# Index stage of the batch two ahead issued around the router chain; queries and keys assembled from the PSUM bank

**Profile.** The page is one execution under the profiler, slowest core; times in us unless marked ns, Lnnn a source line. Parts: engine busy times, 40 slices in busy tenths (PEclk is TensorE's granted clock), DMA queues, the critical chain, the costliest instruction groups (busy, mean ns, idle before and its releaser), DMA issues.

```text
span 1630.3 us, 21261 instructions
## 1 busy us (share of the span) xinstructions
PE 1382.2 (85%) x7248; PEld 928.8 (57%) x7248; DVE 1217.3 (75%) x2637; ACT 857.8 (53%) x1486; POOL 463.6 (28%) x358
## 2 busy tenths in 40 slices
PE   3458888898988988888889888876599999999997
PEld 2335565564565465465556455444477677776765
DVE  4968878878878978887887886424667967887775
ACT  3224764583583574475475475346255455555553
POOL 4000050050050041032023014005344544554554
PEclk8569999999999999999989999888699999999999
DMA  4000000000000000000000002000000000000000
GB/s 143 10 4 14 8 7 15 1 14 8 8 14 8 8 14 4 11 14 1 15 14 1 14 8 108 14 1 17 1 1 8 7 1 7 7 1 8 7 7 7
DMA packets 14955, 22.77 MB, mean 14 GB/s; under 512 B 7040, under 2 KB 7808, under 8 KB 14208
## 3 DMA queue, kind: packets, MB, share of 16 engines
q1 hardware_dynamic: 14848, 21.43, 4.5%
HBM read 10.66 MB, written 2.10 MB: 8 GB/s over the span
## 4 chain that ended last, share of the span: by engine, by line
PE 42%; DVE 37%; ACT 6%; issue 6%; POOL 4%; DMA 3%; SPq 2%; POOLq 0%; DVEq 0%; ACTq 0%
DVE nm L789 6%; DVE sc_sb L772 5%; DVE m L770 5%; PE S L1192 4%; PE S L1099 4%; PE S L1101 4%; PE S L1100 4%; PE S L1193 3%; DVE sc_sb L758 3%; PE V L1099 3%; PE S L1222 3%; PE S L1223 2%; PE V L1101 2%; PE V L1100 2%; POOL h_lo L385 2%
## 5 line engine op out<-in xcount | busy, mean ns | idle before, releaser
L412 POOL TENSOR_TENSOR h_lo<-hs_sb,h_hi 128x512 fp32r<-128x512 f32 x168 | 219.5, 1307 | 238.4 <-ACT h_hi L622 238.0
L489 ACT ACTIVATE scratch<-S 128x1024 f32<-128x1024 f32 (+3 forms) x256 | 174.6, 702 | 198.0 <-PE S L1223 194.9
L789 DVE TENSOR_REDUCE nm<-S 128x2 f32<-128x256 f32 (+3 forms) x256 | 201.6, 820 | 59.7 <-PE S L1193 58.0
L385 POOL TENSOR_TENSOR h_lo<-scratch,h_hi 128x512 fp32r<-128x512 f32 x128 | 169.1, 1331 | 137.5 <-ACT scratch L532 134.7
L1192 PE MATMUL S<-bad,nbig 128*128 128x384 bf16 (+3 forms) x512 | 162.1, 329 | 54.0 <-DVE nm L789 25.8
L1039 DVE TENSOR_TENSOR gu_sb<-sg_sb,S 128x512 f32<-128x512 f32 x168 | 114.8, 684 | 103.7 <-PE S L1101 65.9
L1193 PE MATMUL S<-k_g,q_m 128*128 128x384 f32 (+3 forms) x512 | 191.0, 458 | 0.0
L1223 PE MATMUL S<-q_m,k_g 128*128 128x256 f32 (+3 forms) x512 | 180.5, 430 | 0.0
L614 ACT ACTIVATE sg_sb<-S 128x512 f32<-128x512 f32 x168 | 100.3, 597 | 120.6 <-PE S L1101 120.3
L377 POOL TENSOR_TENSOR ve<-ms,rms_eps 128x4 f32<-128x4 f32 x8 | 3.6, 444 | 558.7 <-ACT aoT L517 558.7
L1222 PE MATMUL S<-badT,nbig 128*128 128x256 bf16 (+3 forms) x512 | 150.4, 309 | 12.8 <-DVE nm L789 7.9
(11 more groups left out here) (243 smaller groups left out, 3323.6 us busy)
## 6 DMA issues: line engine op xcount, KB each, us to landing
q_m<-q_g SPq DMA_DIRECT2D x128, 64.0 KB, 2.0
x_all<-in_x SPq DMA_DIRECT2D x8, 256.0 KB, 2.6
scratch<-in_w SPq DMA_DIRECT2D x2, 1024.0 KB, 5.9
q_m<-nmT SPq DMA_DIRECT2D x128, 2.0 KB, 1.7
out<-yout SPq DMA_DIRECT2D x8, 256.0 KB, 2.0
stage<-in_gate SPq DMA_DIRECT2D x1, 1344.0 KB, 5.8
stage<-in_up SPq DMA_DIRECT2D x1, 1344.0 KB, 8.6
stage<-in_down SPq DMA_DIRECT2D x1, 1344.0 KB, 11.3
```

Source lines behind the costliest of these rows:

```text
L385: nc.gpsimd.tensor_tensor(h_lo[:, n % HR, :], h_sb[:, n % HR, :], h_hi[:, n % HR, :].bitcast(F32), ALU.subtract).then_inc(lo_ready.sem, 1)
L412: nc.gpsimd.tensor_tensor(h2_lo[:, r, :], hs_sb[:, r, :], h2_hi[:, r, :].bitcast(F32), ALU.subtract).then_inc(lo2_ready.sem, 1)
L489: nc.scalar.activation(probs[:, e % 4, :, 0:w], S[:, 2 * p:2 * p + 2, 0:w], ACT.Exp, scale=SCALE)\
L789: nc.vector.tensor_reduce(nm[:, g, i, 2 * p:2 * p + 2], S[:, 2 * p:2 * p + 2, 0:n_i], AX.X, ALU.max, negate=True).then_inc(max_done.sem, 1)
```

**Starting point.**

| what | value |
|---|---|
| median of three runs | 1624.47 us |
| the profiled execution | 1632.19 us, its span 1630.3 us |
| TensorE busy | 1382.2 us, 85% of the span |
| VectorE busy | 1217.3 us, 75% |
| ScalarE busy | 857.8 us, 53% |
| GpSimd busy | 463.6 us, 28% |
| mean granted TensorE clock | 0.925 of full speed |
| x2 addition (line 852), first and last of 8 starts | 186.7 and 1086.5 us |

**Reference program.**

```python
x  = layernorm(x);  xn = rmsnorm(x, norm1_w)
q, k, v = heads(xn @ wq), heads(xn @ wk), heads(xn @ wv)          # 16 heads of 8
qI, kI, wI = xn @ idx_wq, xn @ idx_wk, xn @ idx_ww                # 4 index heads of 64
idx = sum_h wI[h] * relu(qI[h] @ kI.T)                            # causal
mask = top_k(idx, 64) & causal
x  = x + softmax(where(mask, q @ k.T / sqrt(8), -1e9)) @ v @ wo
xn2 = rmsnorm(x, norm2_w)
w  = top-2 weights of softmax(xn2 @ gate_w)                       # router, 4 experts
x  = x + sum_e w[e] * (gelu(xn2 @ w1[e] + b1[e]) @ w2[e] + b2[e])
```

**Patch.** The normalised tokens and their statistics get two buffers, by the parity of the batch. The index stage of b+2 is issued earlier: statistics and normalisation in the last two groups of attention, its projections between those of b+1 around the router chain, its keys behind the first three `hidden` blocks. The value rows of b+1 move behind them too. ScalarE writes one form of a projection; VectorE takes the other operand from the PSUM bank. The ring of gelu buffers has three slots, not four. `variances`, `product`, `rounds`, `pick`, `expert_out` stay as they are.

```diff
-        xt_hi = sb("xt_hi", [P, T], F32R)
+        xt_hi = sb("xt_hi", [P, 2, T], F32R)          # xt_lo, mvx, rsx likewise
+HR1 = LAG1                                            # 3; was HR = 4
 # GpSimd, body: the power for rsx
-                for n in range(N1):
-                    if front and n == NORM_AT:
-                        power(rsx, vex, 2 * NT, var_ready, var_ready.at(b + 2, 1), rstd_ready)
+                if front:                             # ahead of ms_ready and the loop
+                    power(rsx[:, b % 2, :], vex, 2 * NT, var_ready, var_ready.at(b + 2, 1), rstd_ready)
 # ScalarE
-            def parts(b, n):
...
-                nc.scalar.copy(kq_t[:, n % 2, :].bitcast(F32R), src)
-                nc.scalar.activation(kq_u[:, n % 2, :], src, ACT.Identity, bias=..., scale=...).then_inc(split_tu.sem, 1)
+            def index_high(b, n):
+                act.wait_ge(iq_ps.sem, iq_ps.at(b, n + 1))
+                if n >= 2:
+                    act.wait_ge(iq_done.sem, iq_done.at(b, n - 1))
+                nc.scalar.copy(iq_t[:, n % 2, :].bitcast(F32R), iq_bank(n)).then_inc(iq_hi.sem, 1)
+            def high(b, m):
...                                                   # the same for keys and queries, into kq_t
                 last.then_inc(ms_ready.sem, 1)
+                high(b+1, 1); high(b+1, 2); index_high(b+2, 0); index_high(b+2, 1)
+                high(b+1, 3); index_high(b+2, 2); high(b+1, 4); index_high(b+2, 3)
...                                                   # in the gelu loop
+                    if front and n == 0:
+                        index_keys(b + 2)
+                    if ahead and n == 1:
+                        high(b + 1, G + 1)
+                    elif ahead and n == 2:
+                        values_in(b + 1)
+                    elif ahead and n in (3, 4):
+                        high(b + 1, G + n - 1)
 # VectorE
+            def index_query(b, n):
+                dve.wait_ge(iq_hi.sem, iq_hi.at(b, n + 1))
+                nc.vector.scalar_tensor_tensor(qi[:, n, :], iq_t[:, n % 2, :], sm1[:, C_SPLIT:C_SPLIT + 1], iq_bank(n),
+                                               ALU.mult, ALU.add).then_inc(iq_done.sem, 1)
...
                 for g in range(G):
+                    if front and g == G - 1:
+                        norm_apply(b + 2)
                     if ahead:
                         rank_keys(b + 1, g)
+                    if front and g == G - 2:
+                        norm_stats(b + 2)
...
+                if front:
+                    norm_split(b + 2)
                 dve.wait_ge(att_ps.sem, att_ps.at(b, 1))
                 nc.vector.tensor_tensor(x2[:, :, :], x1[:, :, :], tiles(M0), ALU.add).then_inc(x2_ready.sem, 1)
                 first_norm(b + 1); assemble(b + 1, 0)
+                index_weights(b + 2); assemble(b + 1, 1)
                 dve.wait_ge(rms_ready.sem, rms_ready.at(b, 1))
...                                                   # xm
-                assemble(b + 1, HI + 1)
+                assemble(b + 1, 2); index_query(b + 2, 0)
                 dve.wait_ge(xmT_ps.sem, xmT_ps.at(b, 1))
                 split_weighted(M0, C_NW2, xm_hi[:, :], xm_lo[:, :]).then_inc(xmT_ready.sem, 1)
-                assemble(b + 1, HI + 2); assemble(b + 1, HI + 3)
+                index_query(b + 2, 1); assemble(b + 1, 3)
                 dve.wait_ge(gate_ps.sem, gate_ps.at(b, 1))
...
+                index_query(b + 2, 2); assemble(b + 1, 4); index_query(b + 2, 3)
...                                                   # after the ranks
-                norm_stats(b + 2)
+                index_keys(b + 2)
...                                                   # rounds and assemble as before
-                norm_apply(b + 2); expert_out(b, 0); norm_split(b + 2); expert_out(b, 1); index_weights(b + 2)
-                assemble(b + 2, 0..1); expert_out(b, 2); assemble(b + 2, 2..3); expert_out(b, 3)
+                for e in range(E1):
+                    expert_out(b, e)
 # TensorE
             def index_project(b, n):
                 if n >= 2:
-                    pe.wait_ge(split_tu.sem, split_tu.at(b, n - 1))
+                    pe.wait_ge(iq_done.sem, iq_done.at(b, n - 1))
...
+                elif m == NKQ - 2 and b >= 1:         # in key_query(b, m)
+                    pe.wait_ge(kb_ready.sem, kb_ready.at(min(b + 1, NB - 1), 1))
...                                                   # body
+                    if front and g == G - 1:
+                        norm_transpose(b + 2)         # ahead of out_transpose(b, g)
...
                 transposed(M0, lambda i: an[:, i, :], ident[:, :]).then_inc(aoT_ps.sem, 1)
-                key_query(b + 1, HI + 1)
+                index_rows(b + 2)
...                                                   # wo
-                value_rows(b + 1); key_query(b + 1, HI + 2..HI + G)
+                key_query(b + 1, 1); key_query(b + 1, 2); index_project(b + 2, 0); index_project(b + 2, 1)
+                key_query(b + 1, 3); index_project(b + 2, 2)
                 pe.wait_ge(xm_ready.sem, xm_ready.at(b, 1))
                 transposed(M0, lambda i: xm[:, i, :], ident[:, :]).then_inc(xmT_ps.sem, 1)
+                key_query(b + 1, 4); index_project(b + 2, 3)
                 pe.wait_ge(xmT_ready.sem, xmT_ready.at(b, 1))
...                                                   # gate logits, hidden(0..2)
-                key_query(b + 1, HI + G + 1..HI + G + 3)
+                index_keys(b + 2); key_query(b + 1, 5); value_rows(b + 1)
                 for n in range(N1):
                     expert_sum(n)
                     if n + LAG1 < N1:
                         hidden(n + LAG1)
...
+                    if ahead and n < 2:
+                        key_query(b + 1, 6 + n)
-                        if n == 9:
-                            norm_transpose(b + 2)
-                        elif n == 11:
-                            index_rows(b + 2); index_project(b + 2, 0); index_project(b + 2, 1)
-                        elif n == 13:
-                            index_project(b + 2, 2); index_project(b + 2, 3)
-                if front:
-                    index_keys(b + 2)
```

More of the change, by code:

```diff
@@ L50 @@
 C_SPLIT = C_B2 + E1
-C_GW = C_SPLIT + 9
+C_GW = C_SPLIT + 4
 N_SMALL1 = C_GW + E1
@@ L55 @@
 HR = 4
-LAG1, NORM_AT, WT_AT, MASK_AT = 3, 2, 2, 6
+LAG1, WT_AT, MASK_AT = 3, 2, 6
+HR1 = LAG1
 LAG = 3
@@ L116, in build @@
             sig("wi_ps"), sig("wi_ready"), sig("ki_ps"), sig("ka_ready"), sig("kb_ready"))
-        NSPLIT = HI + 2 * G
-        split_ps, split_tu, split_done = sig("split_ps", NSPLIT), sig("split_tu", NSPLIT), sig("split_done", NSPLIT)
+        NKQ = 2 * G
+        kq_ps, kq_hi, kq_done = sig("kq_ps", NKQ), sig("kq_hi", NKQ), sig("kq_done", NKQ)
+        iq_ps, iq_hi, iq_done = sig("iq_ps", HI), sig("iq_hi", HI), sig("iq_done", HI)
         NIDX = NT * HI
@@ L171, in build @@
         kq_t = sb("kq_t", [P, 2, T])
+        iq_t = sb("iq_t", [P, 2, T])
         w1_hi = sb("w1_hi", [P, E1 * F1], F32R)
@@ L185, in build @@
         xm_lo = sb("xm_lo", [P, T], F32R)
-        mvx = sb("mvx", [P, NT, 2])
+        mvx = sb("mvx", [P, 2, NT, 2])
         vex = sb("vex", [P, 2 * NT])
-        rsx = sb("rsx", [P, 2 * NT])
+        rsx = sb("rsx", [P, 2, 2 * NT])
         x1 = sb("x1", [P, NT, D])
@@ L216, in build @@
         sq = tiles(aoT[:, :])
-        h_hi = sb("h_hi", [P, HR, T], F32R)
-        h_lo = sb("h_lo", [P, HR, T], F32R)
+        h_hi = sb("h_hi", [P, HR1, T], F32R)
+        h_lo = sb("h_lo", [P, HR1, T], F32R)
         ms = sb("ms", [P, NT])
@@ L519, in body @@
                 if ahead:
[L520 to L523, removed]
+                    high(b + 1, 1)
+                    high(b + 1, 2)
+                if front:
+                    index_high(b + 2, 0)
+                    index_high(b + 2, 1)
+                if ahead:
+                    high(b + 1, 3)
+                if front:
+                    index_high(b + 2, 2)
+                if ahead:
+                    high(b + 1, 4)
+                if front:
+                    index_high(b + 2, 3)
                 act.wait_ge(lg_ready.sem, lg_ready.at(b, 1))
@@ L528, in body @@
                     act.wait_ge(up_ps.sem, up_ps.at(b, n + 1))
-                    if n >= HR:
-                        act.wait_ge(down_done.sem, down_done.at(b, n - HR + 1))
+                    if n >= HR1:
+                        act.wait_ge(down_done.sem, down_done.at(b, n - HR1 + 1))
                     for dst in (h_hi, h_sb):
-                        last = nc.scalar.activation(dst[:, n % HR, :], S[:, n % LAG1, :], ACT.Gelu_apprx_tanh,
+                        last = nc.scalar.activation(dst[:, n % HR1, :], S[:, n % LAG1, :], ACT.Gelu_apprx_tanh,
                                                     bias=sm1[:, C_B1 + n:C_B1 + n + 1])
                     last.then_inc(h_ready.sem, 1)
-                    if ahead and 1 <= n <= LAG1:
```

(140 more changed lines are left out.)

91 lines of the change are left out of this document (44 added, 47 removed).

**Estimate beforehand.** VectorE paces attention, then a serial router chain and nearly full expert blocks; 6 to 7 us off the tail, less delays in router and attention, nets about 8 us: 1616 us, range 1594 to 1634.

**Outcome.** Run time went up by 1.2%.

The changed kernel takes 1645.28 us (median of four runs, 1638.39 to 1648.48) against 1625.15 us before: ratio 1.0117, 95% interval 1.007 to 1.0163. It is slower by 1.2%, outside the predicted range of 1594 to 1634 us.

The account below looks back on a forecast made before the run.

Parts of the forecast that it names:

- The split of 1.5 us fits in the 2.58 us in which VectorE waits for TensorE.: In attention: the 1.5 us split of the normalised tokens hides in VectorE's 2.58 us wait for TensorE.
- Attention loses 2 to 2.7 us for statistics and normalisation.: VectorE's attention chain: statistics (0.87 us plus 0.7 of small steps) and normalisation (near 1.1) cost 2 to 2.7 us.
- The gate starts near 585.6, that is 3.6 us later, behind two waits on index queries.: Router chain: index projections three and four wait for queries on VectorE; gate near 585.6 rather than 582.04, first gelu near 590.
- The tail of the blocks alone is worth 6 to 7 us.: End of the expert blocks: removing the index work and normalisation of b+2 would alone be worth 6 to 7 us.
- Net 0.8 to 1.5 us a batch, about 8 us.: Whole kernel: 0.8 to 1.5 us a batch, times six, plus 1 or 2 us from batch 6 and the start.
- ScalarE's shorter work wins back 2 us by block 5.: Expert blocks: ScalarE writing one form, not two, wins back some 2 us of the later first gelu by block 5.
- A clock held at full speed in the router stretch, up to 3 us a batch.: Router stretch, clock 0.80: if new work closes gaps and holds full speed, up to 3 us a batch more, near 1600.
- The strongest way to slower: Two waits on index queries and one on keys stack: chain loses 5 to 6 us a batch, 1636 us; slower 0.25.

**Why the prediction was wrong.**

The main cause: issuing the index stage early put VectorE work and twelve index-row products into the chain that leads to x2, and two index queries into the chain from x2 to the gate. That half of the change cost about 48 us and hid a gain of 28 us from the other half. With the assembly from the PSUM bank alone the kernel took 1596.76 us, before the change 1625.15, with both halves 1645.28. Per batch, against the kernel with the bank half alone, the move lengthened attention by 6.40 us (67.68 against 61.28) and the way from x2 to the gate by 3.52 us (10.13 against 6.61); it gave back 0.40 us from gate to first gelu and 1.95 us in the expert blocks, and the stage behind them was 0.38 us longer. That is 7.95 us, times six batches 47.7 us, beside 48.5 us between the medians. The moved half also holds a ring of three gelu buffers in place of four and the later value rows; neither was run alone. The value rows left the stretch between x2 and the gate and joined the expert blocks, and the ring acts in the blocks too. The blocks got shorter, so the loss doesn't lie there, but these two may have kept that gain small.

Point by point:

- **"The split of 1.5 us fits in the 2.58 us in which VectorE waits for TensorE."** This is the step that failed, and it turned the sign. It looked at the engine that does the split and not at the one that reads it: the prediction put the index rows ahead of x2 at nothing. They need the split, and the output projection that makes x2 stands behind them in TensorE's queue. From the last attention output to x2 the changed kernel took 6.17 us in batch 3 (6.08 in the mean of six), the kernel before 2.58. The split accounts for 0.1 us of the difference, the twelve row products for 2.6, and the output projection at half speed for 0.9. That is 3.5 us a batch where the forecast net gain was 0.8 to 1.5. That the rows hold up the projection fits the Trainium skill, PSUM — Partial Sum Buffer, section "Engine vs sequencer instructions": matmuls start and complete in program order.
- **Attention loses 2 to 2.7 us for statistics and normalisation.** The work itself was sized well: 1.5 us for the statistics with their small steps, and 1.11 us rather than 3.15 for the normalisation, 2.6 us in all. But TensorE was idle for 2.94 us ahead of the last transpose, the granted clock of the 12 us up to x2 was 0.79 rather than 1.00 (parts of it at 1.2 GHz, parts at 2.4 GHz), and index rows and output projection took 4.6 us. With this work out of attention the idle time was 0.51 us and they took 2.5. Attention lost 6.3 us in all. With statistics and normalisation alone taken back out of it, it fell by 4.9 us and the kernel to 1634.07 us.
- **The gate starts near 585.6, that is 3.6 us later, behind two waits on index queries.** Close: 3.2 us later, with waits of 1.34 and 1.58 us. The first gelu came 2.2 us later, not 3.6. With just the third and fourth index projections, which wait for these queries, moved behind the gate it started at 7.16 us behind x2, and the kernel took 1632.72 us.
- **The tail of the blocks alone is worth 6 to 7 us.** Too large. From the first gelu to the last product it fell by 3.80 us, and 1.85 us of that come with the bank half alone; the move itself is worth 1.95 us. The value rows of the next batch came into the blocks as the index rows and queries left, so TensorE's busy time between first gelu and last product fell by just 2.9 us in batch 3 (32.87 to 29.95). The prediction took the last product to end near 620 rather than 622.8, but 622.8 is the end of the index keys, and the last expert product of that batch ended at 622.2. Behind x2 it came 1.6 us earlier in the mean (45.65 against 47.24 us).
- **Net 0.8 to 1.5 us a batch, about 8 us.** The sum doesn't close by its own terms: 2.8 to 3 us won at the end less 2 to 2.7 us in attention is 0.1 to 1.0 us a batch, and 2 to 8 us in all with the 1 or 2 us added. This is small beside the 20 us measured the other way.
- **ScalarE's shorter work wins back 2 us by block 5.** This is all that the prediction gave the bank half, and only inside the changed order. On the kernel before it was worth 28 us (1625.15 to 1596.76): 1.85 us a batch in the blocks, 1.56 between them and the first exponential, 0.62 between gate and gelu, 0.29 ahead of the gate. That the forecast missed by 29 us and not by more is luck: this gain, not foreseen, offset more than half of what the other half of the change cost. ScalarE lost 58 us of work (857.8 to 800.1), and two of the four query joins of a batch fell from 1.70 to 0.74 us. How the 28 us split between ScalarE, those joins and the clock (granted 0.98 of full speed from 180 to 1000 us, before 0.96) was not tried and stays open.
- **A clock held at full speed in the router stretch, up to 3 us a batch.** It didn't come: 17 us from x2 on were granted 0.84 against 0.80, and the 12 us ahead of x2 lost more, 0.79 against 1.00.
- **The strongest way to slower** named waits on queries and keys in the chain (1636 us). The waits on queries were there; the rows ahead of x2 were missing from it.

With normalisation, index rows and two queries all placed elsewhere the kernel took 1610.88 us, still 14 us above the bank half alone, so none of the early places tried beat the tail of the blocks. Much of these 14 us lies ahead of the loop: in the traces, 11.8 us apart, the first x2 came 6.9 us later than with the bank half alone, and 4.7 us were lost from the first x2 to the last. Within a batch the gate is 1.15 us later and the first gelu 2.4 us later, of which the expert blocks win most back.

**What to carry to other kernels.**

Idle time on one engine isn't a slot until the consumer has been followed through the other engine's queue: work put there delays whatever stands behind its consumer, and moving that consumer by one place (index rows behind the output projection, 1645.44 us) only changes what it delays. A change of two halves is best timed by halves: here one gave 28 us and the other took 48. Where VectorE joins two SBUF tensors while GpSimd is at work, look whether one operand can stay in PSUM.

**What the runs showed of the hardware.**

- VectorE's join of 128x512 took 1.70 us with both operands in SBUF beside GpSimd's subtractions, and 0.74 us there with one of them in PSUM. GpSimd gained too: its subtractions took 1.48 us each beside the slow joins (four in 5.91 us) and 1.26 us each beside the fast ones (three in 3.78 us). The Trainium skill, SBUF — State Buffer, section "Who interferes with whom", says that a VectorE instruction with two SBUF inputs contends with a GpSimd instruction that reads SBUF, and one with at most one SBUF input outside the two-port modes doesn't; the joins agree.
- The normalisation, a `tensor_scalar` with one SBUF tensor as input, took 3.15 us beside GpSimd and 1.11 us without. The same section says that `tensor_scalar` can enter a mode with two ports, in which the engine that issues first holds the shared pair and the other blocks. The times fit that; no run here shows the mode itself.
- In batch 3 the longer idle stretch went with half speed behind it. The same twelve index-row products, with TensorE idle for 2.94 us ahead of the transpose before them, were issued 0.21 us apart; with 0.51 us idle, 0.11 us apart:

```profile
590.17 0.35 PE L1125 MATMUL M<-proj_hi,xt_lo 128*128 128x4 f32 x1
590.38 0.35 PE L1123 MATMUL M<-proj_hi,xt_hi 128*128 128x4 f32 x1
```

(changed kernel), and

```profile
580.45 0.25 PE L1127 MATMUL M<-proj_hi,xt_lo 128*128 128x4 f32 x1
580.56 0.25 PE L1125 MATMUL M<-proj_hi,xt_hi 128*128 128x4 f32 x1
```

(statistics and normalisation in the blocks).
- From the last x2 to the end of the span, which holds the last batch's blocks and the untouched second layer, the profiled executions took between 535.6 us (bank half alone) and 543.8 us (before), though these two kernels run the same code there. A pair of single traces can thus differ by 8 us for no reason in the change.
